# Attention layers in a decoder kernel: one early load cut in two, and the weight split moved within its turn

## The chip, the core and the metric

The kernel runs on one core of a Trainium2 chip. A core has five engines with queues of their own, which meet only through semaphores: TensorE (PE in the profile; PEld is its weight load), VectorE (DVE), ScalarE (ACT), GpSimd (POOL) and SyncE (SP), which here issues all the loads and stores. The metric is the device time of one execution in microseconds; lower is better.

## What is computed

A decoder over 16 sequences of 256 tokens of width 128: six layers of attention with a feed-forward part, then a cross-attention and a mixture of experts. The change lies in the six layers:

```python
def _linear_attn(q, k, v):
    q = jax.nn.softmax(q, axis=-1)
    k = jax.nn.softmax(k, axis=-2)
    context = jnp.einsum('bhnd,bhne->bhde', k, v)
    return jnp.einsum('bhnd,bhde->bhne', q, context)
...
for i in range(DEPTH):                      # 6 layers
    xn = _layernorm(x, ln1_w[i], ln1_b[i])
    q, k, v = heads(xn @ wq[i]), heads(xn @ wk[i]), heads(xn @ wv[i])
    x = merged(_linear_attn(q, k, v)) @ wo[i] + bo[i] + x
    xn = _layernorm(x, ln2_w[i], ln2_b[i])
    hdn = xn @ w1[i]
    x = jnp.where(hdn >= 0, hdn, LEAKY_SLOPE * hdn) @ w2[i] + x
```

## The kernel before

The 4096 tokens are 32 tiles of 128 rows. Four tiles are a group (`GT` = 4), so there are 8 groups; X holds all of them on chip. An item is one group in one layer, 48 in all. The attention is a pipeline of turns: in turn i, item i does its first norm, k, q, v and context, item i-1 its residual and second statistics, item i-2 its second norm, and item i-3 its feed-forward part. Each engine has a function `turn(i)` in which its share of the four items stands in a fixed order, written by hand; an engine works strictly in that order and waits at semaphores. Turns 0 to 3 are written out, turns 4 to 35 are two passes of a loop of 16 turns, turns 36 to 50 are written out again.

**The weights.** Products that feed k, q, v and the hidden layer are made in three parts from a high and a low half of each operand (`parts`, L1542 to L1544). So each layer's wk, wq, wv and w1 (`w_in`, 128 x 896) are split once: ScalarE copies the high half into `w_hi` (`split`, L902), VectorE subtracts it for `w_lo` (`split_low`, L1178). `split_layer(i)` says in which turn: half a layer ahead, in turns 4, 12, 20, 28 and 36 for layers 1 to 5. There ScalarE does it first in its turn, ahead of `leak` of item i-3 (L918), and VectorE ahead of `hidden` of item i-3 (L1173), behind the statistics `stats1(i + 1)`. Layer 0 is split ahead of turn 0.

**The end of a turn.** On TensorE: half of the down product (L1685), the transposes of `hat` of item i+1 (L1537), the other half, and the ctx_wo product (L1706). On ScalarE: `scaled` for item i-2 (y and y_hi, L909 and L911), then `scaled` for item i+1, once TensorE has turned its `hat`. On VectorE: qsum and qrec, the second statistics of item i-1 (L1161, L1167), the residual add of item i-3 (L1352), `ctx_wo` with the bias rows (L1358). On POOL: y_lo of item i-2 (L716), `qn` (L769), y_lo of item i+1, and then the second norm (L702 to L711) and, in the next turn, the first (L687 to L697).

**The start.** SP loads the first group's four tiles (`x_first`), the norms' weights, layer 0's weights, then the other 28 tiles and the bias rows (both counted in `x_rest`), layer 1's weights, and what later phases need. In turn 0 VectorE takes the first group's statistics, splits the low half of layer 0's weights, waits until `x_rest` is complete, scales the bias rows by 1/8 (L1299) and goes on to the second group's statistics.

Of the kernel before, what the change touches and what calls it, by code (L numbers as in the profile page):

```python
# [11 lines left out]
ALU = mybir.AluOpType  # L12
# [6 lines left out]
TILES = TOKENS // P  # L19
GT = 4  # L20
# [3 lines left out]
DEPTH, HEADS, FF = 6, 8, 512  # L24
# [135 lines left out]
def decoder_kernel(nc, a, out):  # L160
    x_tok = a["x"].rearrange("b (h p) d -> p (b h) d", p=P)
# [3 lines left out]
    with ExitStack() as ctx:  # L165
        def sb(name, shape, dt=F32):
            return ctx.enter_context(nc.sbuf_tensor(name, shape, dt))

        def sem(name):
            return ctx.enter_context(nc.semaphore(name))  # L170
# [3 lines left out]
        X = sb("X", [P, TILES, DIM])  # L174
# [75 lines left out]
        def own(name, shape, dt=F32):  # L250
            return phase.enter_context(nc.sbuf_tensor(name, shape, dt))
# [8 lines left out]
        bo_rows = own("bo_rows", [P, DEPTH * DIM])  # L260
# [132 lines left out]
            "down", "xhi", "moet", "ot", "res", "raw", "mv", "ve", "cen", "final")}  # L393
        spread_in = [sem(f"spread_in{n}") for n in range(SPREADS)]
        x_first, x_rest, x0_in, ln_in = sem("x_first"), sem("x_rest"), sem("x0_in"), sem("ln_in")
        wts_in = [sem("wts_in0"), sem("wts_in1")]
        ident_ok = sem("ident_ok")
        ln_turned, ln_ok = sem("ln_turned"), sem("ln_ok")
# [3 lines left out]
        s_whi, s_wlo, s_bo, s_leak = map(sem, ("s_whi", "s_wlo", "s_bo", "s_leak"))  # L402
# [8 lines left out]
        def tiles(i):  # L411

            g = i.slot(GROUPS)
            return slice(GT * g, GT * g + GT)
# [6 lines left out]
        def par(i):  # L421

            return i.off // GROUPS % 2
# [12 lines left out]
        def split_layer(i):  # L436

            n = i + GROUPS // 2
            return n if i.slot(GROUPS) == GROUPS // 2 and n.real else None
# [68 lines left out]
        def last(i, k):  # L508

            return i.reg is None and i.off == ITEMS + LAG - 1 - k  # L510
# [51 lines left out]
        def _(sp):  # L562
# [9 lines left out]
                sp.dma_start(w_2[n][:], a["L0_attn_w2"][bass.ds(l, 1)].rearrange("l (c k) n -> k (l c) n", k=P)).then_inc(wts_in[n], 16)  # L572

            load_weights(0, 0)
            sp.dma_start(X[:, GT:TILES, :], x_tok[:, GT:TILES, :]).then_inc(x_rest, 16)
            sp.dma_start(bo_rows[:], a["L0_attn_bo"].rearrange("(o l) d -> o (l d)", o=1).broadcast_to([P, DEPTH * DIM])).then_inc(x_rest, 16)
            load_weights(1, 1)
            sp.dma_start(X0[:], x_tok).then_inc(x0_in, 16)
# [314 lines left out]
        def _(act):  # L893
# [5 lines left out]
            def split(n):  # L899

                act.wait_ge(wts_in[par(n)], wts_value(n))
                act.activation(w_hi[par(n)][:], w_in[par(n)][:], ACT.Copy).then_inc(s_whi, GROUPS)  # L902
# [38 lines left out]
            def cross_blocks(i):  # L941

                if i.reg is None and i.off == 0:
                    act.wait_ge(cx["quad"], 4)
                act.wait_ge(cx["key"], i.done(KEY_STEPS))
                for h in range(QUAD):
                    ins = act.activation(keys[i.slot(2)][:, :, h, :], key_parts[:].bitcast(F32), ACT.Copy, scale=quad_rows[:, h:h + 1])
                ins.then_inc(cx["keys"], 1)
# [12 lines left out]
            def turn(i):  # L961
                n1, n2, n3 = i - 1, i - 2, i - 3
                if i.reg is None and i.off == 0:
                    split(i)
                    scaled(i, y, turn_a, 0, s_t1, s_y1, y1_hi, s_y1hi)
                if split_layer(i):
                    split(split_layer(i))
                if n3.real:
                    leak(n3, 0)
                if n1.real:  # L970
                    act.wait_ge(s_tq, n1.done())
                    act.activation(qn_t[:], turn_b, ACT.Copy).then_inc(s_qnt, 1)
                if n3.real:
                    leak(n3, 1)
                for job in drain_jobs(i, 0):
                    if job >= PLAIN_JOBS:
                        turn_weights_out(job)
                if i.real:
                    act.wait_ge(s_kmax, i.done())
                    for b in range(GB):  # L980
                        rows = slice(b * SEQ, (b + 1) * SEQ)
                        act.activation(kexp_t[:, rows], k_ps[:, rows], ACT.Exp, bias=nkmax[:, b:b + 1],  # L982
                                       accum_out=ksum[:, b:b + 1]).then_inc(s_kexp, 1)
                if n3.real:
                    leak(n3, 2)
                    leak(n3, 3)
                if last(i, 2):
                    cross_rows_out(first_group)
                for job in drain_jobs(i, 1):
                    if job >= PLAIN_JOBS:  # L990
                        turn_weights_out(job)
                if i.real:

                    act.wait_ge(s_qsh, i.done())
                    act.activation(v[:], qv_ps[:, :, 1, :], ACT.Copy).then_inc(s_v, 1)
                    act.wait_ge(s_tk, i.done())
                    act.activation(kexp[:].rearrange("p t n -> p (t n)"), turn_b, ACT.Copy).then_inc(s_kcopy, 1)
                    act.activation(qexp[:], qsh[:], ACT.Exp).then_inc(s_qexp, 1)
                if n2.real:
                    scaled(n2, y, turn_a, 2, s_t2, s_y2, y2_hi, s_y2hi)  # L1000
                for job in drain_jobs(i, 2):
                    if job >= PLAIN_JOBS:
                        turn_weights_out(job)
                if last(i, 2):
                    cross_queries_out(first_group)

                    act.wait_ge(s_wlo, ITEMS)
                    for buf in vals:
                        act.activation(buf[:].rearrange("p b (q n) -> p (b q) n", q=2),
                                       head_mask[:, 0:VCOLS // 2].unsqueeze(1).to_broadcast([P, 2 * GB, VCOLS // 2]),  # L1010
                                       ACT.Copy, scale=0.0).then_inc(cx["zero"], 1)
                if last(i, 0):
                    cross_queries_high(first_group)
                    stack_zeros(0)
                    cross_blocks(first_group)
                if (i + 1).real:
                    if n2.real:
                        act.wait_ge(s_y2lo, n2.done())
                    scaled(i + 1, y, turn_a, 0, s_t1, s_y1, y1_hi, s_y1hi)
# [116 lines left out]
        def _(dve):  # L1136
# [18 lines left out]
            def stats2(n):  # L1155

                if (n - 1).real:
                    dve.wait_ge(s_hat2, (n - 1).done())
                dve.wait_ge(s_x2, n.done())
                for t in range(GT):  # L1160
                    ins = dve.bn_stats(raw2[:, t, :], X[:, tiles(n), :][:, t, :])  # L1161
                ins.then_inc(s_raw2, 1)
                gathered = fixed(dve, n.done())
                dve.wait_ge(x_rest, 16)
                dve.wait_ge(s_raw2, gathered)
                for t in range(GT):
                    ins = dve.bn_aggr(mv2[:, t, :], raw2[:, t, :])  # L1167
                ins.then_inc(s_mv2, 1)
# [6 lines left out]
            def split_low(n):  # L1175

                dve.wait_ge(s_whi, split_done(n))
                dve.tensor_tensor(w_lo[par(n)][:], w_in[par(n)][:], w_hi[par(n)][:].bitcast(F32), ALU.subtract).then_inc(s_wlo, GROUPS)  # L1178
# [112 lines left out]
            def turn(i):  # L1291
                if i.reg is None and i.off == 0:
                    dve.wait_ge(x_first, 16)
                    stats1(i)
                    split_low(i)


                    dve.wait_ge(x_rest, 32)
                    dve.tensor_scalar(bo_rows[:], bo_rows[:], 1.0 / HEADS, None, ALU.mult).then_inc(s_bo, 1)  # L1299
                if (i + 1).real:  # L1300
                    stats1(i + 1)
                n1, n3 = i - 1, i - 3
                if split_layer(i):
                    split_low(split_layer(i))
                if n3.real:
                    hidden(n3, 0)
                if i.real:
# [39 lines left out]
                    dve.reciprocal(qrec[:], qsum[:]).then_inc(s_qrec, 1)  # L1347
                if n1.real:
                    stats2(n1)
                if n3.real:  # L1350
                    dve.wait_ge(s_w2, n3.done())
                    dve.tensor_tensor(X[:, tiles(n3), :], res_ps, X[:, tiles(n3), :], ALU.add).then_inc(s_x3, 1)  # L1352
                if i.real:
                    folded = fixed(dve, i.done())
                    dve.wait_ge(s_bo, 1)
                    dve.wait_ge(s_cwo, folded)
                    for b in range(GB):
                        ins = dve.scalar_tensor_tensor(ctx_wo[:, b, :], ctx_wo_ps[:, b, :], krec[:, b:b + 1], layer_cols(bo_rows, i),  # L1358
                                                       ALU.mult, ALU.add)
                    ins.then_inc(s_cwos, 1)  # L1360
# [598 lines left out]
```

## Time and profile before

| | us |
|---|---|
| median of three runs | 1180.66 (1180.48 to 1182.59) |
| the profiled execution | 1183.94 |
| its span in the profile | 1182.2 |
| TensorE busy | 1105.9 (94%) |
| VectorE busy | 865.2 (73%) |
| POOL busy | 755.2 (64%) |
| ScalarE busy | 700.1 (59%) |
| chain that ended last: TensorE, VectorE, issue | 66%, 15%, 6% |

The span is the part of the profiled execution between its first and last recorded instruction; 1.7 us lie around it. The shares are averages over three stages: the attention up to about 625 us, the cross-attention up to about 845 us, and the experts. A matmul's end is modelled, and consecutive matmuls overlap, so distances between starts say more than durations.

### The profile page before, as it was taken

What the parts mean: (1) busy time and instruction counts of PE and PEld (TensorE: products, weight loads), DVE (VectorE), ACT (ScalarE), POOL (GpSimd) and SP (SyncE); (2) the same over time, 40 slices, a digit from 0 to 9 for tenths busy, and PEclk for the clock granted to TensorE, in tenths of its full rate; (3) what the DMA queues carried; (4) which work ended last, traced back from release to release, by engine and by line L of the source; (5) the groups of instructions that cost most, each with busy time, mean ns of one, the idle gap of its engine ahead of it and who ended that gap; (6) DMA issues with size and microseconds to landing.
All of it is one profiled execution on the core that took longest, in us unless ns stands there. A gap on an engine that the chain in (4) does not pass through costs nothing.

```text
span 1182.2 us, 22468 instructions
## 1 busy us (share of the span) xinstructions
PE 1105.9 (94%) x7000; PEld 962.8 (81%) x7000; DVE 865.2 (73%) x2561; ACT 700.1 (59%) x1302; POOL 755.2 (64%) x811
## 2 busy tenths in 40 slices
PE   4899999999999999999999698998899999999996
PEld 3799989998998999899998587787677777877774
DVE  3778778777877877887878566675577777677764
ACT  3566666656666666666665545545566566656653
POOL 5778778777877877787876243441266556555664
PEclk8999999999999999999999899999999999999998
DMA  8400000010000000000000111111123333333431
GB/s 247 97 1 1 1 28 2 1 29 2 2 1 28 2 1 28 2 2 1 1 2 1 34 48 27 32 48 28 47 101 117 119 110 117 110 118 107 121 108 61
DMA packets 43771, 57.06 MB, mean 48 GB/s; under 512 B 6856, under 2 KB 20112, under 8 KB 43664
## 3 DMA queue, kind: packets, MB, share of 16 engines
q1 hardware_dynamic: 43664, 55.74, 15.8%
q8 instruction: 54, 0.88, 0.3%
q14 instruction: 53, 0.43, 0.1%
HBM read 46.80 MB, written 2.62 MB: 42 GB/s over the span
## 4 chain that ended last, share of the span: by engine, by line
PE 66%; DVE 15%; issue 6%; POOL 4%; ACT 3%; DMA 2%; SPq 1%; DVEq 0%; POOLq 0%; ACTq 0%
PE bank L1685 14%; PE bank L1542 9%; PE bank L1544 9%; PE bank L1543 8%; PE bank L1537 5%; PE bank L1675 4%; PE bank L1759 4%; PE bank L1661 3%; DVE bank L1499 3%; POOL gated L859 3%; DVE hmax L1373 2%; PE bank L1653 2%; DVE eh_lo L1510 2%; PE bank L1706 2%; PE bank L1749 1%
## 5 line engine op out<-in xcount | busy, mean ns | idle before, releaser
L859 POOL TENSOR_TENSOR gated<-silu,spread 128x512 f32<-128x512 f32 x128 | 165.0, 1291 | 130.7 <-ACT silu L1115 106.6
L716 POOL TENSOR_TENSOR y_lo<-y,y_hi 128x512 fp32r<-128x512 f32 x96 | 122.6, 1277 | 117.3 <-ACT y_hi L911 117.3
L1685 PE MATMUL bank<-w,hid 128*128 128x128 f32 x1536 | 186.8, 275 | 2.0 <-DVE hid L1173 1.4
L1685 PEld LDWEIGHTS bank<-w,hid 128*128 128x128 f32 x1536 | 178.9, 192 | 3.4 <-DVE hid L1173 2.2
L918 ACT ACTIVATE leaky<-bank 128x512 f32<-128x512 f32 x192 | 114.7, 598 | 88.8 <-PE bank L1544 81.6
L1510 DVE TENSOR_TENSOR eh_lo<-bank,eh_hi 128x512 fp32r<-128x512 f32 x136 | 93.4, 687 | 67.2 <-ACT eh_hi L1105 66.7
L1173 DVE TENSOR_TENSOR hid<-bank,leaky 128x512 f32<-128x512 f32 x192 | 129.6, 679 | 2.3 <-ACT leaky L918 1.9
L909 ACT ACTIVATE y<-bank,ln_cols 128x512 f32<-128x512 f32 x96 | 75.2, 784 | 83.1 <-PE bank L1537 81.7
L1115 ACT ACTIVATE silu<-bank 128x512 f32<-128x512 f32 x136 | 81.3, 598 | 68.7 <-PE bank L1544 66.8
L1542 PE MATMUL bank<-y_hi,w_hi 128*128 128x512 f32 x240 | 104.6, 436 | 10.8 <-POOL y_lo L716 4.4
L1105 ACT ACTIVATE eh_hi<-bank 128x512 fp32r<-128x512 f32 x136 | 81.3, 598 | 49.9 <-DVE bank L1499 46.3
L1499 DVE TENSOR_TENSOR bank<-gated,bank 128x512 f32<-128x512 f32 x128 | 88.5, 691 | 13.3 <-POOL gated L859 12.3
L1544 PE MATMUL bank<-y_lo,w_hi 128*128 128x512 f32 x240 | 95.4, 397 | 0.0
L1543 PE MATMUL bank<-y_hi,w_lo 128*128 128x512 f32 x240 | 94.8, 395 | 0.0
L1352 DVE TENSOR_TENSOR X<-bank,X 128x512 f32<-128x512 f32 x48 | 33.2, 691 | 63.9 <-PE bank L1685 63.9
L982 ACT ACTIVATE kexp_t<-bank,nkmax 128x256 f32<-128x256 f32 x96 | 44.6, 469 | 56.6 <-DVE nkmax L1309 56.6
L1542 PE MATMUL bank<-eh_hi,e_down_hi 128*128 128x512 f32 x136 | 57.9, 425 | 8.9 <-DVE eh_lo L1510 8.5
L1537 PE MATMUL bank<-ident,hat 128*128 128x128 f32 x384 | 58.6, 276 | 5.6 <-POOL hat L697 5.6
L911 ACT ACTIVATE y_hi<-y 128x512 fp32r<-128x512 f32 x96 | 60.5, 630 | 3.0
L1542 PEld LDWEIGHTS bank<-y_hi,w_hi 128*128 128x128 f32 x240 | 45.6, 190 | 19.5 <-DVE hid L1173 7.5
L1373 DVE TENSOR_REDUCE hmax<-bank 128x16 f32<-128x1024 f32 x32 | 37.3, 1206 | 32.1 <-PE bank L1729 32.1
L1759 PE MATMUL bank<-prob_t,vals 128*128 128x256 f32 x256 | 59.9, 381 | 0.0
(254 smaller groups left out, 3143.3 us busy)
## 6 DMA issues: line engine op xcount, KB each, us to landing
spread<-comb_rows SPq DMA_DIRECT2D x256, 128.0 KB, 2.9
q_stack<-qp_hi SPq DMA_DIRECT2D x64, 64.0 KB, 2.0
q_stack<-qp_lo SPq DMA_DIRECT2D x32, 64.0 KB, 2.0
out_x<-final SPq DMA_DIRECT2D x8, 256.0 KB, 2.8
w_in<-in_L_attn_w SPq DMA_DIRECT2D x6, 256.0 KB, 2.5
w<-in_L_attn_w SPq DMA_DIRECT2D x6, 256.0 KB, 3.4
ctx_rows<-in_ctx SPq DMA_DIRECT2D x1, 512.0 KB, 11.6
comb_rows<-comb_t SPq DMA_DIRECT2D x8, 64.0 KB, 1.6
```

Of the source, the lines that this page charges most:

```text
L716: pool.tensor_tensor(lo[:], y[:], hi[:].bitcast(F32), ALU.subtract).then_inc(s_lo, 1)
L859: pool.tensor_tensor(gated[:, at, :], silu[:, at, :], spread[:, p % SPREADS, :], ALU.mult).then_inc(mx["gated"], 1)
L918: act.activation(leaky[:, c % 2, :], hid_ps[c % 2], ACT.Copy, scale=LEAK).then_inc(s_leak, 1)
L1173: dve.tensor_tensor(hid[:, c, :], hid_ps[c % 2], leaky[:, c % 2, :], ALU.max).then_inc(s_lrelu, 1)
L1499: dve.tensor_tensor(eh_ps[:, at, :], scaled_gate[:, at, :], up_ps[:, at, :], ALU.mult).then_inc(mx["h"], 1)
L1510: dve.tensor_tensor(eh_lo[:, at, :], eh_ps[:, at, :], eh_hi[:, at, :].bitcast(F32), ALU.subtract).then_inc(mx["hlo"], 1)
L1537: ins = pe.transpose(dst[:, t * P:(t + 1) * P], src[:, t, :], ident[:])
L1542: pe.matmul(dst, w_hi, x_hi, start=start, stop=False)
L1543: pe.matmul(dst, w_lo, x_hi, start=False, stop=False)
L1544: return pe.matmul(dst, w_hi, x_lo, start=False, stop=stop)
L1685: ins = pe.matmul(res_ps[:, t, :], hid[:, c, t * P:(t + 1) * P], w_2[par(n3)][:, c, :], start=(c == 0), stop=(c == FC - 1))
L1759: ins = pe.matmul(sums[:, cols], vals[n.slot(2)][:, b, at:at + DIM], prob_t[p % PROBS][:, cols], start=(q == 0 and b == 0), stop=(q == XPA ...
```

## The change

The load of the other 28 tiles becomes two: four tiles (the second group) with a semaphore of their own, `x_second`, and then 24. VectorE waits for `x_second` before the second group's statistics and for `x_rest` one turn later; the scaling of the bias rows moves behind qrec, ahead of the first `ctx_wo`. In the turns that split weights, ScalarE does so between its two `scaled`, and VectorE between the second statistics and the residual add of item i-3.

```diff
+        x_second = sem("x_second")
...
-            sp.dma_start(X[:, GT:TILES, :], x_tok[:, GT:TILES, :]).then_inc(x_rest, 16)
+            sp.dma_start(X[:, GT:2 * GT, :], x_tok[:, GT:2 * GT, :]).then_inc(x_second, 16)
+            sp.dma_start(X[:, 2 * GT:TILES, :], x_tok[:, 2 * GT:TILES, :]).then_inc(x_rest, 16)
...
@@ ScalarE, turn(i)
-                if split_layer(i):
-                    split(split_layer(i))
                 if n3.real:
                     leak(n3, 0)
...
                     cross_blocks(first_group)
+                if split_layer(i):
+                    split(split_layer(i))
                 if (i + 1).real:
...
@@ VectorE, turn(i)
                     split_low(i)
+                    dve.wait_ge(x_second, 16)
+                if i.reg is None and i.off == 1:
                     dve.wait_ge(x_rest, 32)
-                    dve.tensor_scalar(bo_rows[:], bo_rows[:], 1.0 / HEADS, None, ALU.mult).then_inc(s_bo, 1)
                 if (i + 1).real:
                     stats1(i + 1)
                 n1, n3 = i - 1, i - 3
-                if split_layer(i):
-                    split_low(split_layer(i))
...
                     stats2(n1)
+                if split_layer(i):
+                    split_low(split_layer(i))
                 if n3.real:
                     dve.wait_ge(s_w2, n3.done())
...
+                if i.reg is None and i.off == 0:
+                    dve.wait_ge(x_rest, 32)
+                    dve.tensor_scalar(bo_rows[:], bo_rows[:], 1.0 / HEADS, None, ALU.mult).then_inc(s_bo, 1)
                 if i.real:
                     folded = fixed(dve, i.done())
                     dve.wait_ge(s_bo, 1)
```

VectorE at the start, before: BN_STATS and BN_AGGR are a group's statistics, w_lo the low half of layer 0's weights.

```order
L1146 BN_STATS raw<-X 128x6 x4
L1152 BN_AGGR mv<-raw 128x2 x4
L1178 TENSOR_TENSOR w_lo<-w_in,w_hi 128x896
L1299 TENSOR_SCALAR bo_rows<-bo_rows 128x768
L1146 BN_STATS raw<-X 128x6 x4
L1152 BN_AGGR mv<-raw 128x2 x4
L1309 TENSOR_REDUCE nkmax<-bank 128x2
L1318 TENSOR_REDUCE qmax<-bank 128x32
```

The same place of VectorE after the change:

```order
L1180 TENSOR_TENSOR w_lo<-w_in,w_hi 128x896
L1148 BN_STATS raw<-X 128x6 x4
L1154 BN_AGGR mv<-raw 128x2 x4
L1310 TENSOR_REDUCE nkmax<-bank 128x2
L1319 TENSOR_REDUCE qmax<-bank 128x32
L1321 TENSOR_TENSOR qsh<-bank,qmax 128x512
L1341 TENSOR_TENSOR ctx_m<-bank,head_mask 128x256
L1344 RECIPROCAL krec<-ksum 128x2
L1346 TENSOR_REDUCE qsum<-qexp 128x32
L1348 RECIPROCAL qrec<-qsum 128x32
L1358 TENSOR_SCALAR bo_rows<-bo_rows 128x768
L1364 SCALAR_TENSOR_TENSOR ctx_wo<-bank,krec,bo_rows 128x128 x2
```

The scaling of the bias rows went from ahead of the second group's statistics to right ahead of the first ctx_wo.

VectorE in the first turn of the loop, one that splits weights, before (from the statistics of the next item on):

```order
L1146 BN_STATS raw<-X 128x6 x4
L133 REGISTER_ALU
L1152 BN_AGGR mv<-raw 128x2 x4
L1177 REGISTER_ALU
L1178 TENSOR_TENSOR w_lo<-w_in,w_hi 128x896
L1172 ISA
L1173 TENSOR_TENSOR hid<-bank,leaky 128x512
L1309 TENSOR_REDUCE nkmax<-bank 128x2
```

The same turn after the change, from qrec on:

```order
L1348 RECIPROCAL qrec<-qsum 128x32
L1160 REGISTER_ALU
L1163 BN_STATS raw<-X 128x6 x4
L1169 BN_AGGR mv<-raw 128x2 x4
L1179 REGISTER_ALU
L1180 TENSOR_TENSOR w_lo<-w_in,w_hi 128x896
L1354 REGISTER_ALU
L1355 TENSOR_TENSOR X<-bank,X 128x512
L1364 ISA
L1364 SCALAR_TENSOR_TENSOR ctx_wo<-bank,krec,bo_rows 128x128 x2
```

w_lo went from ahead of hid to ahead of the residual add (X).

ScalarE in that turn, before:

```order
L902 ACTIVATE w_hi<-w_in 128x896
L915 ISA
L918 ACTIVATE leaky<-bank 128x512
L971 REGISTER_ALU
L972 ACTIVATE qn_t<-bank 128x512
```

And after:

```order
L911 ACTIVATE y<-bank,ln_cols 128x512
L913 ACTIVATE y_hi<-y 128x512
L903 ISA
L904 ACTIVATE w_hi<-w_in 128x896
L133 REGISTER_ALU
L911 ISA
L911 ACTIVATE y<-bank,ln_cols 128x512
L913 ACTIVATE y_hi<-y 128x512
```

w_hi went from the head of the turn to between its two y.

## Rows read from the trace of the kernel before

**Rows 1.** Busy time by stage: stretch, length, PE, PEld, DVE, ACT, POOL, clock, DMA, GB/s

```profile
51.38:625.00 573.62, 568.14 (x4254) 525.41 (x4253) 456.59 (x1388) 364.99 (x720) 450.46 (x492) 1.00 0.02 7
```

**Rows 2.** The chain of waits at the start: start, us, what

```profile
6.67 10.16 DMA bo_rows<-in_L_attn_bo
16.86 0.56 DVE bo_rows L1299
...
18.69 0.57 DVE nkmax L1309
...
20.63 0.60 ACT v L995
...
31.68 0.70 DVE qmax L1318
...
33.13 0.60 ACT v L995
...
43.22 0.60 ACT v L995
```

**Rows 3.** Timeline, end of turn 12: start, us, engine, line, operation [idle before <-releaser]

```profile
174.56 1.06 POOL L769 TENSOR_TENSOR qn<-qexp,qrec 128x512 f32<-128x512 f32 x1
...
174.95 0.38 DVE L1167 BATCH_NORM_AGGREGATE mv<-raw 128x2 f32<-128x6 f32 x4
...
174.96 0.78 ACT L909 ACTIVATE y<-bank,ln_cols 128x512 f32<-128x512 f32 x1 [1.71 <-PE bank L1537]
...
176.67 0.69 DVE L1352 TENSOR_TENSOR X<-bank,X 128x512 f32<-128x512 f32 x1 [1.34 <-PE bank L1685]
...
189.31 0.69 DVE L1352 TENSOR_TENSOR X<-bank,X 128x512 f32<-128x512 f32 x1 [1.34 <-PE bank L1685]
```

**Rows 4.** Timeline, turn 12 around the split

```profile
162.48 0.61 PE L1706 MATMUL bank<-w_o,ctx_m 128*128 128x128 f32 x4
...
164.99 1.04 POOL L707 TENSOR_TENSOR cen<-X,mv 128x512 f32<-128x512 f32 x1
...
165.06 1.92 DVE L1178 TENSOR_TENSOR w_lo<-w_in,w_hi 128x896 fp32r<-128x896 f32 x1
...
167.64 0.50 PE L1542 MATMUL bank<-y_hi,w_hi 128*128 128x512 f32 x1 [0.59 <-DVE hid L1173]
...
176.47 0.61 PE L1706 MATMUL bank<-w_o,ctx_m 128*128 128x128 f32 x4
```

**Rows 5.** Timeline, turn 0

```profile
8.57 0.95 ACT L902 ACTIVATE w_hi<-w_in 128x896 fp32r<-128x896 f32 x1 [2.72 <-DMA w<-in_L_attn_w]
...
9.62 1.09 DVE L1178 TENSOR_TENSOR w_lo<-w_in,w_hi 128x896 fp32r<-128x896 f32 x1 [3.52 <-ACT w_hi L902]
...
14.79 0.63 PE L1544 MATMUL bank<-y_lo,w_hi 128*128 128x512 f32 x1
...
17.52 0.28 PE L1544 MATMUL bank<-w_lo,y_hi 128*128 128x256 f32 x1
...
24.99 0.35 DVE L1347 RECIPROCAL qrec<-qsum 128x32 f32<-128x32 f32 x1
...
25.70 0.61 DVE L1358 SCALAR_TENSOR_TENSOR ctx_wo<-bank,krec,bo_rows 128x128 f32<-128x128 f32 x2 [0.35 <-PE bank L1706]
```

**Rows 6.** Timeline of PE, around turns 4 and 20

```profile
60.83 0.61 PE L1706 MATMUL bank<-w_o,ctx_m 128*128 128x128 f32 x4
...
73.96 0.61 PE L1706 MATMUL bank<-w_o,ctx_m 128*128 128x128 f32 x4
...
264.98 0.61 PE L1706 MATMUL bank<-w_o,ctx_m 128*128 128x128 f32 x4
...
267.50 0.49 PE L1542 MATMUL bank<-y_hi,w_hi 128*128 128x512 f32 x1 [1.92 <-issue]
...
280.65 0.61 PE L1706 MATMUL bank<-w_o,ctx_m 128*128 128x128 f32 x4
```

**Rows 7.** Busy time by stage, columns as in rows 1: the start

```profile
21.70:31.00 9.30, 8.16 (x32) 7.12 (x33) 3.89 (x15) 3.36 (x8) 5.91 (x7) 0.50 1.04 267
```

## The prediction

> **What bounds the kernel now.** I read the stage table first. From 51 to 625 us, the stretch in which the attention turns follow each other, TensorE is busy 568 of 574 us [rows 1]: the attention is TensorE's own time, and an edit can win there only where that engine still stops. There are two such kinds of place. The first is the start, where the pipeline fills. The chain of waits shows a transfer there, not an engine: the bias rows land 10.16 us after their issue, VectorE then scales them, and everything up to the first v on ScalarE (20.63) follows in a row [rows 2]. The second kind is the turn in which a layer's weights are split. A regular turn takes 12.64 us (the residual add of one turn to that of the next, 176.67 to 189.31 [rows 3]); turn 12, measured from one ctx_wo product to the next, takes 176.47 - 162.48 = 13.99, and inside it TensorE waits for VectorE's hid twice: the first of these rows shows 0.59 [rows 4]. The reader is to see that hid is late because w_lo (1.92) stands right before it on VectorE.
>
> **Edit 1: second group's rows on their own, bias rows later.** Before, VectorE ends its first w_lo at 9.62 + 1.09 = 10.71 and then waits for the bias rows until 16.86 [rows 2, 5]. Now it waits only for 256 KB that are issued right behind the first layer's weights. The last of those weights let ScalarE start at 8.57 [rows 5]; a transfer of the same size queued next lands, I estimate, between 9 and 11 us (no row shows this one). Even at 14 nothing would be late: the statistics of the second group take from the end of the scaling (16.86 + 0.56) to nkmax at 18.69, some 1.3 us [rows 2], and the next thing VectorE needs is the first k product, whose last part ends at 14.79 + 0.63 = 15.42 [rows 5]. So nkmax and the statistics go off the path, and the next bound is the end of the first q and v products: the last of them starts at 17.52 and takes 0.28, so qmax can start at 17.83. From qmax to v is 33.13 - 31.68 = 1.45 us in the following turn [rows 2]; v then starts at 19.28 instead of 20.63. **Gain 1.35 us.** Everything after v (kexp, the context product, ctx_m, qsum, qrec, qn, y_lo, the next k) hangs on v in the same order as before, so the 1.35 us travel on unchanged until TensorE is the bound, and from there to the end.
>
> The scaling of the bias rows (0.56) now stands between qrec and ctx_wo. qrec ends at 25.34 - 1.35 = 24.0; the rows landed at 16.83 before, and one more issue on SP ahead of them (0.4 to 0.9 us) leaves 6 us of room. ctx_wo could start at 24.35 and starts at 24.55: 0.2 us late on VectorE, which delays the third group's statistics by as much. POOL, which reads them, is still in y_lo then. I count it as nothing; without that cover it would cost at most the 0.56. The later wait for the rest of x at turn 1 is over before it is reached. Queued behind that wait is all of VectorE, so a late landing would show at once. On SP one issue is added, ahead of the bias rows and of layer 1's weights; those are first split in turn 4 at 61 us.
>
> **Edit 2: the split.** Five turns carry one (4, 12, 20, 28, 36). What each costs now, from the start of one ctx_wo product to the next against 12.64: turn 12: 1.35; turn 28 and turn 36 show the same 0.59 idle and the same 1.92 for w_lo, so 1.35 each; turn 4: 73.96 - 60.83 = 13.13, so 0.49; turn 20: 280.65 - 264.98 = 15.67, so 3.03, but there the loop jumps back and TensorE stands 1.92 us for its own instructions [rows 6], which stays. That leaves at most 1.1 for the split; TensorE's restart after the jump takes some of it, and I take 0.9. Together 0.49 + 3 x 1.35 + 0.9 = **5.4 us**.
>
> What the new places cost. ScalarE's w_hi (0.95 [rows 5]) goes in front of y1, where ScalarE idles 1.71 us until TensorE has turned hat [rows 3]: it fits, nothing waits. VectorE's w_lo goes between the second statistics (they end at 174.95 + 0.38 = 175.33) and the add at 176.67, an idle of 1.34 us that TensorE ends [rows 3]. How long it takes there depends on POOL. In turn 12 w_lo started 0.07 after POOL's cen and took 1.92, which I read as the rest of cen (0.97, to 166.03) and 0.95 of its own [rows 4]. At the new place POOL is in qn until 175.62 [rows 3], so w_lo would end near 175.62 + 0.95 = 176.57, inside the idle. Taken instead at 1.92 flat, it would end at 177.25, 0.58 late. Turn 12 says what 0.58 costs: 1.92 there cost TensorE 1.35, so 0.57 are absorbed [rows 4]. Both ends give nothing; only a longer hold costs, which is a rival below. I take zero.
>
> The Trainium skill, page "SBUF — State Buffer", section "Who interferes with whom", has this as an exclusive hold: of a VectorE operation with two SBUF inputs and a POOL operation that reads SBUF, the one that starts first keeps the port for its whole length and the other stands. By that rule the new w_lo takes about 1.24 and the sum is the same 5.4; by the flat 1.92 it needs the 0.57 of cover as well. The trace agrees: cen, which started first, kept its 1.04 us, and w_lo beside it took 1.92 [rows 4].
>
> **Sum.** 1.35 + 5.4 = 6.8 us. The profiled execution took 1183.94 with a span of 1182.2; it would take 1177.1 with a span of 1175.4. The median of the runs is 1180.66, 3.3 under the profiled one; less 6.8 it is **1173.9**.
>
> **Rivals.** *The clock at the start.* From 21.7 to 31.0 us the granted clock is 0.50, the lower level of 1.2 GHz [rows 7]; it fell after TensorE had stood between the first products and the first transposes (17.8 to 20.4). From v to v, the turn that lies mostly at the low level took 33.13 - 20.63 = 12.50, the next one, at 2.4 GHz, 43.22 - 33.13 = 10.09 [rows 2]. With kexp ready earlier the transposes follow the products directly and the idle after them is about 2.0 instead of 2.6 us. If the clock stays up, the same chain is 2.4 us shorter: 1171.5. Against it: the stretch is still thin, and the clock may fall a little later all the same. The Trainium skill, "TensorE: Matmul & The Clock Gate", Part 1, makes the lower level the state after idling and the upper one a release by sustained work, whose moment varies between runs of one kernel; by it either outcome can come. The fall after the idle agrees with it.
>
> *The second group lands no earlier.* If its packets share the engines with the 1.5 MB behind them, VectorE stands as long as before: 5.4 alone, 1175.2. So too if the low clock lasts further into turn 1 than before. Against it: it is issued first, on one queue.
>
> *The cost only moves.* If w_lo at its new place is held about 2 us past the add (two further POOL operations of 1.0 to 1.1), TensorE loses again some 1.4 per turn, and the start alone remains: 1179.3. For it: POOL's work around the end of the turn is dense. Against: POOL has finished qn and waits for ScalarE there.
>
> *Slower.* VectorE is let in only after three further POOL operations: 3.1 us late, 0.57 absorbed, 2.5 x 5 = 12.6 lost against 6.8 won: 1186.5. Five turns that lose 1.4 us each give all of the 6.8 back, and 1.9 each make it slower by 0.2%. Nothing in six w_lo rows shows a hold longer than one operation.
>
> **How the numbers follow.** Forecast 0.48, clock stays up 0.27, no gain at the start 0.09, the cost only moves 0.12, slower 0.04. A measurement of this kernel tells about 0.2% (2.4 us) from no change. Faster by more than that: 0.48 + 0.27 + 0.09 = 0.84; within it: 0.12; slower: 0.04. The range leaves out the last two cases: from 1171.5 less 1.5 for the spread of runs (2.1 between the three shown) to half of the split's gain lost with a run at the upper end: 1170.0 to 1178.0.
>
> **What would show it.** Right: VectorE's second statistics near 11 us, the first qmax near 17.8, v at 19.3; w_lo inside the idle before the add, lasting 1.0 to 1.3; split turns of 12.6 with no wait for hid; turn 20 at about 14.8. Wrong: a wait for x_second past 14 us, w_lo of 1.9 or more with a late add, or TensorE waiting for y_lo or hid in turns 4, 12, 20, 28, 36. A granted clock of 1.00 between 21 and 31 us would mean the first rival.

## The result, and the profile after

The changed kernel takes **1179.51 us** (median of 22 runs, 1174.18 to 1185.25), the kernel before 1185.04 in 22 runs, the three of the table ahead of the prediction among them (1180.48 to 1191.25): a ratio of **0.9942, 95% interval 0.9927 to 0.9957**. That is 6.9 us faster, between 5.1 and 8.7; the means lie 6.8 us apart, the medians 5.5. The prediction had the gain, 6.8 us, and missed the time: 1179.51 lies above its range of 1170.0 to 1178.0.

The profiled execution of the changed kernel took 1180.57 with a span of 1178.8, only 3.4 us less than that of before. First the place where the gain was forecast. Busy time by stage after the change, columns as in rows 1: the attention's stretch [rows 1], the start [rows 7], the turn in which the loop jumps back, and the handover to the experts.

```profile
21.70:31.00 9.30, 6.63 (x41) 5.50 (x40) 6.20 (x19) 4.05 (x10) 5.69 (x6) 0.89 0.92 254
51.38:625.00 573.62, 571.17 (x4280) 530.00 (x4280) 458.92 (x1396) 367.08 (x720) 451.44 (x495) 1.00 0.03 7
260.00:268.00 8.00, 6.07 (x30) 5.06 (x29) 3.99 (x14) 2.06 (x5) 6.72 (x8) 0.79 0.02 6
816.00:836.00 20.00, 16.17 (x64) 14.32 (x65) 7.51 (x14) 8.56 (x13) 0.00 (x0) 0.58 0.00 1
```

The reader is to see two things. TensorE is now busy 571.2 of these 573.6 us (568.1 before; the same stretch of time now reaches some 6.8 us further into the work). And the clock stands at 0.58 in a stretch of 20 us that neither edit touches; here is the same stretch of time in the kernel before, which holds its handover too:

```profile
816.00:836.00 20.00, 14.80 (x84) 12.83 (x82) 10.80 (x21) 8.29 (x17) 3.12 (x3) 0.91 0.04 11
```

The last nkmax of the attention starts at 608.46 against 615.25, 6.8 us earlier; the kernel before, then the changed kernel:

```profile
615.25 0.69 DVE L1309 TENSOR_REDUCE nkmax<-bank 128x2 f32<-128x512 f32 x1 [0.50 <-PE bank L1544]
```

```profile
608.46 0.69 DVE L1310 TENSOR_REDUCE nkmax<-bank 128x2 f32<-128x512 f32 x1 [0.52 <-PE bank L1550]
```

From there to the end of the execution it took 572.1 us after (1180.57 less 608.46) and 568.7 before (1183.94 less 615.25). So 3.4 us were given back in later stages whose code is the same.

**The start** (answers to rows 2 and 5). The chain of waits, after: the transfer of the bias rows is gone from it, and qmax follows the products.

```profile
16.12 0.21 PE bank L1549
17.55 0.70 DVE qmax L1319
18.28 0.70 DVE qsh L1321
19.00 0.60 ACT v L995
...
29.98 0.60 ACT v L995
...
40.07 0.60 ACT v L995
```

VectorE's timeline there, after:

```profile
9.60 1.09 DVE L1180 TENSOR_TENSOR w_lo<-w_in,w_hi 128x896 fp32r<-128x896 f32 x1 [3.66 <-ACT w_hi L904]
10.61 0.86 DVE L1148 BATCH_NORM_STATS2 raw<-X 128x6 f32<-128x128 f32 x4
11.58 0.38 DVE L1154 BATCH_NORM_AGGREGATE mv<-raw 128x2 f32<-128x6 f32 x4
15.31 0.69 DVE L1310 TENSOR_REDUCE nkmax<-bank 128x2 f32<-128x512 f32 x1 [3.35 <-PE bank L1550]
17.55 0.69 DVE L1319 TENSOR_REDUCE qmax<-bank 128x32 f32<-128x512 f32 x1 [1.55 <-PE bank L1550]
...
23.42 0.50 DVE L1358 TENSOR_SCALAR bo_rows<-bo_rows 128x768 f32<-128x768 f32 x1
```

The second group's statistics start at 10.61 with no wait, qmax at 17.55 (forecast 17.83), v at 19.00 (forecast 19.28, before 20.63). The next turn lasts 10.98 us from v to v where it took 12.50; the granted clock was down for a shorter time (0.89 over 21.7 to 31, before 0.50). The turn after it lasts 10.09 in both, so by the third v (40.07 against 43.22) the start has won 3.15 us.

**Turn 12** (answers to rows 3 and 4). Timeline, end of turn 12, after:

```profile
168.25 0.94 ACT L904 ACTIVATE w_hi<-w_in 128x896 fp32r<-128x896 f32 x1
...
169.65 1.07 POOL L771 TENSOR_TENSOR qn<-qexp,qrec 128x512 f32<-128x512 f32 x1
...
170.33 1.33 DVE L1180 TENSOR_TENSOR w_lo<-w_in,w_hi 128x896 fp32r<-128x896 f32 x1
...
171.75 0.69 DVE L1355 TENSOR_TENSOR X<-bank,X 128x512 f32<-128x512 f32 x1
...
184.39 0.69 DVE L1355 TENSOR_TENSOR X<-bank,X 128x512 f32<-128x512 f32 x1 [1.34 <-PE bank L1691]
```

w_lo took 1.33 and ended where the add's input was ready: the idle of 1.34 us, still there a turn later (184.39), was used up to the last tenth. The residual add ahead of this one starts at 159.10, so the split turn lasts 12.65 us, like any other; it was 13.99.

**Turn 20** (answers to rows 6). TensorE's timeline where the loop jumps back, after:

```profile
260.10 0.61 PE L1712 MATMUL bank<-w_o,ctx_m 128*128 128x128 f32 x4
262.64 0.70 PE L1548 MATMUL bank<-y_hi,w_hi 128*128 128x512 f32 x1 [1.94 <-issue]
263.14 0.63 PE L1549 MATMUL bank<-y_hi,w_lo 128*128 128x512 f32 x1
...
276.50 0.61 PE L1712 MATMUL bank<-w_o,ctx_m 128*128 128x128 f32 x4
```

From ctx_wo to ctx_wo the turn took 16.40 us where it took 15.67, the opposite of the forecast. The first products behind the jump show why: they took 0.70 and 0.63 instead of 0.49 and 0.39, at a clock of 0.79 (260 to 268; in the kernel before it stays at 1.00 behind the jump). The experiments below tell how often that comes.

### The profile page after: what moved, and what is told of

It reads as the page before. It is cut to its first block, busy times and chain, and to the rows that moved or that the text cites. A ratio compares the mean times of both kernels' runs of the same rounds, so it can differ in the third digit from the quotient of the medians.

```text
span 1178.8 us, 22471 instructions
## 1 busy us (share of the span) xinstructions
PE 1108.5 (94%) x7000; PEld 966.8 (82%) x7000; DVE 865.4 (73%) x2561; ACT 701.4 (59%) x1302; POOL 753.1 (64%) x811
## 4 chain that ended last, share of the span: by engine, by line
PE 69%; DVE 13%; issue 6%; POOL 5%; ACT 3%; DMA 1%; SPq 1%; DVEq 0%; POOLq 0%; ACTq 0%
PE bank L1691 14%; PE bank L1548 10%; PE bank L1550 9%; PE bank L1549 9%; PE bank L1543 5%; PE bank L1681 4%; PE bank L1765 4%; PE bank L1667 3%; DVE bank L1505 3%; POOL gated L861 3%; DVE hmax L1379 2%; PE bank L1712 2%; PE bank L1659 2%; DVE eh_lo L1516 2%; PE bank L1755 1%
## 5 line engine op out<-in xcount | busy, mean ns | idle before, releaser
L1681 PE MATMUL bank<-kexp,v 128*128 128x128 f32 x384 | 56.3, 290 | 3.1 <-ACT kexp L997 3.1
```

## The experiments

Two theories at the outset. **Theory 1:** the gain is the prediction's sum, bias rows 1.35 and split 5.4, and only the level was misjudged, since the level of a run follows TensorE's clock. **Theory 2, the rival:** the split brings less than was counted (turn 20 shows a loss), and the start makes up for it by a clock that stays up.

The level first, since it needs no kernel of its own. Every run shows its mean granted clock. Over the 85 runs of the kernel before that were taken beside the experiments, the time falls by 0.66 us for each 0.001 of clock (correlation -0.93); over the 22 of the changed kernel by 0.76 (-0.92). The fastest runs have a clock of 0.99 and the slowest 0.98. The table therefore also gives each mean carried to a clock of 0.985 at 0.7 us per 0.001. What makes the clock fall is a question for the last experiments.

| kernel | median, range (runs) | mean clock | mean | at 0.985 |
|---|---|---|---|---|
| before | 1186.92, 1179.22 to 1190.97 (85) | 0.9852 | 1185.76 | 1185.9 |
| changed kernel | 1179.51, 1174.18 to 1185.25 (22) | 0.9853 | 1179.17 | 1179.4 |
| start only | 1185.22, 1177.59 to 1188.56 (12) | 0.9846 | 1184.23 | 1183.9 |
| split only | 1180.27, 1176.09 to 1187.1 (12) | 0.9848 | 1181.34 | 1181.2 |
| load cut, bias early, split | 1183.97, 1175.06 to 1188.1 (12) | 0.9848 | 1181.69 | 1181.5 |
| bias late, one load, split | 1179.57, 1174.22 to 1183.74 (11) | 0.9849 | 1179.11 | 1179.0 |
| VectorE's split only | 1179.8, 1175.85 to 1182.8 (12) | 0.9860 | 1179.53 | 1180.2 |
| low half twice | 1186.38, 1179.23 to 1189.56 (12) | 0.9842 | 1185.00 | 1184.5 |

(One of twelve runs of "bias late" has a clock of 0.940 at 1182.13 us, far off the line, and is left out of its row. From the scatter about the line, a mean of 12 runs at equal clock is good to about 1 us.)

**The start alone, the split alone.**

```diff
 # start only: the changed kernel, the split put back
 ScalarE, turn(i):  + split(split_layer(i))      at the head
 VectorE, turn(i):  + split_low(split_layer(i))  ahead of hid
 # split only: the kernel before, the split moved as in the change
```

> Only the start is changed (second group's rows loaded on their own, bias rows scaled later); the weights are split where they were before. My theory: the start and the split give apart from each other. The first v comes near 19.0 to 19.3 us as in the changed kernel (20.63 before), the second v 1.4 to 3.2 us earlier than before's 33.13 (more than 1.4 only where the granted clock rises sooner), and the turns 12, 28 and 36 again take 13.99 instead of 12.64. The last nkmax of the attention lies 1.4 to 3.2 us before that of the kernel before (615.25). Ratio to before about 0.998. Rival: the start is worth nothing once TensorE is the bound; then the last nkmax lies at 615 as before, and all of the gain belongs to the split.

> Only the place of the split is changed; the start is that of the kernel before. My theory: the first v stays at 20.6 us; turns 12, 28 and 36 take 12.64 instead of 13.99, turn 4 loses its 0.5, so the last nkmax lies 4.5 to 5.4 us earlier than before at the same clock, ratio about 0.9955. Rival: the split's cost only moves (a late add, TensorE waiting for hid or y_lo): then the split turns stay above 13 us and the ratio is 0.999 or more.

Measured: ratios to the kernel before of 0.9992 [0.9968, 1.0017], which by itself tells nothing from no change, and 0.9963 [0.9936, 0.999]. At equal clock the start is worth 2.0 us and the split 4.7, together 6.7; the two at once are worth 6.5. (Against the 35 runs of the kernel before taken beside these two alone, 1.65 and 4.4.) In the profile of the start alone the last nkmax lies at 613.11, 2.1 us ahead of the kernel before, as expected. Turn by turn the split shows its parts. The excess of three turns around a split over three regular ones, from nkmax to nkmax, is 0.45, 1.34, 3.01, 1.32 and 1.32 in the start alone, and 0.0 in four of five in the split alone. So both edits do what the prediction says, and they add within the 1 us of such means, as theory 1 has it; the start alone is 0.65 above its term, a little of theory 2. The last nkmax of the split alone missed its expectation: 613.37, only 1.9 us earlier instead of 4.5 to 5.4, since the third v came 2.0 us later than in the kernel before (45.22 against 43.22) and turn 20 lost here too (3.69, with a clock of 0.57 at 268 to 272). Of ten profiles of kernels with the moved split, eight show 2.0 to 2.3 there, with a clock that stayed up: the predicted gain of 0.9 is real, and two of the ten lost it again to the clock behind the jump. The three profiles with the split at its old place show no such fall (3.01 to 3.04), too few to tell whether the new place makes it likelier.

**Which part of the start.** Both kernels have the split as well.

```diff
 # load cut, bias early: two loads, but VectorE waits and scales at the old place
 + dve.wait_ge(x_rest, 32)
 + dve.tensor_scalar(bo_rows[:], bo_rows[:], 1.0 / HEADS, None, ALU.mult)
   (ahead of the second group's statistics; both gone from behind qrec)
 # bias late, one load: 28 tiles in one transfer, scaling behind qrec
 + sp.dma_start(X[:, GT:TILES, :], ...).then_inc(x_second, 16)
```

> The changed kernel, but VectorE scales the bias rows at the old place, ahead of the second group's statistics, and so waits there for all loads: of the start only the cut of the load is left. My theory: the bias rows' landing is the wait, so the first v is back at 20.6 to 21.2 us (one more load ahead of them), and the start's gain is gone. Rival: the cut of the load alone brings the second group's work forward; then v stays near 19.0.

> The changed kernel, but the other 28 tiles come in one load again, and VectorE waits for that load ahead of the second group's statistics; the bias rows are scaled late as in the changed kernel. It shows when 28 tiles land. My theory: they land after 13 us; from 15.3 us on the statistics would push nkmax and then qmax back: with a landing at 15.5 the statistics end near 16.8, nkmax at 17.5, qmax at 18.2 and v at 19.6, half of the start's gain. Rival A: they land before 14 us, v stays at 19.0, and the cut was not needed. Rival B: they land with the bias rows near 16.8, and v is at 20.3 or later.

Measured: with the load cut alone v starts at 21.57, no earlier than before; its time at equal clock, 1181.5, is that of the split alone. VectorE's timeline shows the old wait for the bias rows. The second timeline is of the kernel without the cut and with the bias rows late:

```profile
17.81 0.56 DVE L1302 TENSOR_SCALAR bo_rows<-bo_rows 128x768 f32<-128x768 f32 x1 [7.00 <-DMA bo_rows<-in_L_attn_bo]
18.29 0.86 DVE L1148 BATCH_NORM_STATS2 raw<-X 128x6 f32<-128x128 f32 x4
```

```profile
16.01 0.87 DVE L1147 BATCH_NORM_STATS2 raw<-X 128x6 f32<-128x128 f32 x4 [5.37 <-DMA X<-in_x]
...
17.97 0.69 DVE L1318 TENSOR_REDUCE qmax<-bank 128x32 f32<-128x512 f32 x1
```

With one load the statistics wait until 16.01, yet qmax starts at 17.97 and v at 19.42, 0.4 us behind the changed kernel's 17.55 and 19.00, and the time is the same within what can be told (1179.0 against 1179.4). The start's gain is the moved scaling; the cut of the load adds at most these 0.4 us at the first v.

**VectorE's split only.**

```diff
 # the changed kernel, ScalarE's part put back
 ScalarE, turn(i):  + split(split_layer(i))   at the head; gone from between the two scaled
```

> The changed kernel with one part undone: ScalarE splits the weights at the head of the turn again, as before, and VectorE keeps w_lo at its new place. My theory: only VectorE's w_lo stood in the way, ScalarE's move is worth nothing, so turns 4, 12, 28 and 36 stay at 12.64 us with no wait for hid, and the time at equal clock is that of the changed kernel within 0.5 us. Rival: w_hi (0.95 us) ahead of ScalarE's leaky delays hid as w_lo did; then each of the five turns loses some 0.4 us, 2 us in all.

Measured: turns 4, 12, 28 and 36 stay at 12.64 (excess -0.06 to 0.0). The mean at equal clock is 0.8 us above the changed kernel's, which the spread of 12 runs (standard deviation 2.2) doesn't tell from nothing. ScalarE's move brought nothing that the turns show: the wait was VectorE's w_lo.

**How much room the new place has.**

```diff
 + dve.tensor_tensor(ctx_t..., w_in[at][:], w_hi[at][:], ALU.subtract)   # right behind split_low
```

> The changed kernel with the low half of the split computed twice (the second result goes to a tile that is overwritten unread), so that VectorE enters the residual add of each split turn late by one more subtraction, about 1.0 us. The first w_lo of turn 12 ends at 171.66 and the add starts at 171.75, so nothing is left of the idle. Theory: 0.57 us are absorbed, as turn 12 of the kernel before showed, and some 0.4 to 0.5 us are lost in each of five turns, 2 to 2.5 us in all. Rival A: nothing is absorbed at the new place: 1.0 us and more per turn, 5 us or more. Rival B: the add has far more room than I counted and the turns stay at 12.64.

Measured: 5.1 us more than the changed kernel at equal clock, as much as the split had won. The profile shows where: excess of turns 4, 12, 28, 36 of 0.56, 0.30, 0.29 and 1.48, and about half a us in turn 20 (2.66), 3.1 us in all, where 2 to 2.5 were expected. The rest of the difference in the means, 2 us, this profile can't place; in other executions more turns may take the form of turn 36, 1.2 us each, which no profile here shows. The two forms of a late second subtraction (into `ctx_t`) are in this profile, and they show how VectorE and POOL hold each other up. Turn 4, in which VectorE starts first by 0.09:

```profile
71.40 1.08 DVE L1354 TENSOR_TENSOR ctx_t<-w_in,w_hi 128x896 f32<-128x896 f32 x1
71.49 2.14 POOL L718 TENSOR_TENSOR y_lo<-y,y_hi 128x512 fp32r<-128x512 f32 x1 [0.96 <-ACT y_hi L913]
```

Turn 12, VectorE, then POOL, then a weight load of TensorE:

```profile
173.15 1.08 DVE L1354 TENSOR_TENSOR ctx_t<-w_in,w_hi 128x896 f32<-128x896 f32 x1
174.15 0.68 DVE L1357 TENSOR_TENSOR X<-bank,X 128x512 f32<-128x512 f32 x1
```

```profile
173.14 2.25 POOL L718 TENSOR_TENSOR y_lo<-y,y_hi 128x512 fp32r<-128x512 f32 x1 [0.86 <-ACT y_hi L913]
```

```profile
175.44 0.19 PEld L1550 LDWEIGHTS bank<-y_hi,w_hi 128*128 128x128 f32 x1 [0.31 <-POOL y_lo L718]
```

Turn 36:

```profile
479.97 2.17 DVE L1354 TENSOR_TENSOR ctx_t<-w_in,w_hi 128x896 f32<-128x896 f32 x1
482.06 0.68 DVE L1357 TENSOR_TENSOR X<-bank,X 128x512 f32<-128x512 f32 x1
```

```profile
479.87 1.32 POOL L718 TENSOR_TENSOR y_lo<-y,y_hi 128x512 fp32r<-128x512 f32 x1 [0.86 <-ACT y_hi L913]
```

In turns 4 and 12 VectorE takes its 1.08 and POOL 2.14 and 2.25, where its y_lo takes 1.28 elsewhere; in turn 36 POOL started 0.10 earlier, takes 1.32, and VectorE 2.17. The add is due one turn of 12.64 behind the one before it, at 173.32 in turn 12 (160.68 before) and at 480.04 in turn 36 (467.40 before); it is 0.83 and 2.02 us late. The turns lose 0.30 and 1.48, so some 0.5 us are absorbed, near the 0.57 that the prediction took from turn 12 of before, which is another place in the turn. In turn 12 not all of the loss is the add's: a weight load of TensorE also waits 0.31 us for the y_lo that was held. The Trainium skill, "SBUF — State Buffer", section "Who interferes with whom", has it so: whichever starts first keeps the shared port for its whole instruction. Turns 4 and 36 agree, one in each direction; in turn 12 the starts lie 0.01 us apart, POOL's ahead, so that only the durations tell which one held the other.

**TensorE kept busy at the start, and later.** The prediction's first rival, and the spread, are about the clock. These kernels give TensorE products of the identity to do while it waits; nobody reads them.

```diff
 + def keep_warm(at, n):
 +     for _ in range(n):
 +         pe.matmul(bank[:, at, 0:P], ident[:], ident[:], start=True, stop=True)
 # busy start: 10 ahead of the first turned hat, 6 behind it, 6 behind the turned kexp, 3 ahead of qn
 # busy late: 16 between attention and cross stage, 8 ahead of the first turned xb
```

> The changed kernel with matmuls of the identity put into TensorE's idle time of the first two turns (10 ahead of the first transposes, 6 ahead of the first k, 6 behind the turned kexp, 3 ahead of the first turned qn), their results unread. It asks whether the low clock of the start follows from TensorE's idling. Theory: matmuls of the first k run at the upper level (0.39 us instead of 0.63), the granted clock stays at 1.00 between 20 and 24 us, and v of the first turn starts at 17.5 to 18.5 instead of 19.0; all later places come 1.5 to 3 us earlier. Rival: the clock is low at the start whatever TensorE does, and the added matmuls only stand in the way: same time or up to 1 us later.

> The changed kernel with matmuls of the identity in two later idle times of TensorE: 16 in the 5.5 us between the attention and the cross stage, 8 in the 2.7 us ahead of the first turned xb (818.6), results unread. In the profile the clock was 0.50 for 4 and for 16 us behind these two. Theory: the run-to-run spread of some 10 us is the low clock that follows such idling; with the engine busy the clock stays up there, the mean clock of the executions rises from 0.985 to about 0.99, the times move 3 to 6 us down and their spread shrinks. Rival: the moment of the low clock does not depend on what TensorE does just before; then mean, clock and spread stay (mean 1179.2, clock 0.985) or the added matmuls cost up to 2 us.

Measured: 1175.24 (1172.16 to 1177.48, 6 runs) and 1177.93 (1176.08 to 1179.7, 10 runs). With the busy start the durations of the first products are those of the upper level at once (0.47 and 0.39 us where they took 0.76 and 0.63; the granted clock reads 1.00 there in both profiles), v starts at 17.33 and 27.61: 1.7 and 2.4 us ahead of the changed kernel, and the median lies 4.3 us lower, at a mean clock of 0.988. The fall of the clock is put off in its profile, not gone: 0.66 from 32 to 36 us, and at the third v (38.96 against 40.07) only 1.1 us of the 2.4 is left. So this profile places about a quarter of the 4.3 at the start. With the busy later stages the spread falls from 11.1 to 3.6 us and the mean clock rises to 0.989, as the theory had it; the mean time falls by only 1.4 us, less than the 3 to 6 expected. The handover to the experts, busy time by stage as above, busy late:

```profile
816.00:836.00 20.00, 16.31 (x111) 14.55 (x110) 11.16 (x33) 10.72 (x17) 1.94 (x3) 1.00 0.00 0
```

1.00 where the changed kernel had 0.58. Filling two waits of TensorE kept the clock up there and took away two thirds of the spread, which is what the theory asked for: the clock falls behind such waits, and that makes most of the spread. From the last nkmax to the end it took 567.4 us (1177.5 less 610.08), 4.7 less than the changed kernel's profiled execution, whose clock stood at 0.50 for 16 us there.

```diff
 # busy in both: 10, 10, 6 at the start, 4 ahead of qn in turns 1 and 2; 20 and 10 later
 # busy more: and 2 in each turn of the cross stage ahead of the turned hmax
```

> The changed kernel with TensorE kept busy with matmuls of the identity at the start (10, 10, 6, then 4 ahead of the turned qn of turns 1 and 2) and in the two later idle times (20 and 10), results unread: the two experiments before this one together, a version meant to beat both kernels. Theory: the gains add, since each removes a low clock in another place: about 4 us from the start and 2 to 3 us from the handover of the groups, so 1172 to 1174 in the median, a mean clock of at least 0.99, and runs that lie within 5 us of each other where those of the changed kernel lay within 11. Rival: what is gained at the start is lost again because the clock falls later instead (as at 32 us and at 668 us in the two experiments): then no better than the busy start alone, 1175.2.

> The kernel of e9_busy_both with two more matmuls of the identity in every turn of the cross stage, ahead of the turned hmax, where TensorE waits some 0.7 us for VectorE. Theory: the falls of the clock between 660 and 780 us come of these waits; filled, they go, and the time falls by another 1 to 2 us. Rival: the waits are too short to matter and the two matmuls (0.25 us each at the upper level) delay the turned hmax in some turns: the same time as e9_busy_both or up to 2 us more.

Measured: 1171.19 (1170.3 to 1173.46) and **1168.30 (1167.87 to 1169.53)**, five runs each; ratios to the kernel before 0.9857 [0.9831, 0.9883] and 0.9838 [0.9812, 0.9864]. Both beat both kernels. The clock of the last is 0.996 to 0.997, its runs lie within 1.7 us, and its waits of some 0.7 us in the cross stage did matter: another 2.9 us, more than the theory had. Of the first kernel's profile two falls are gone in the second's: 704 to 712 (0.61 and 0.96 in slices of 4 us) and, where the cross stage ends, 816 to 828 (0.69, 0.50, 0.53). Busy time by stage, busy more (the changed kernel's profile had 0.84, 0.50 and 0.81 in the three slices from 656 on); of all its slices only the last ones, from 1156 on, show a lower clock:

```profile
650.00:690.00 40.00, 35.82 (x236) 30.91 (x235) 21.70 (x71) 19.72 (x37) 11.69 (x14) 1.00 0.18 44
816.00:836.00 20.00, 16.23 (x94) 13.52 (x93) 9.14 (x47) 13.04 (x20) 3.33 (x4) 1.00 0.06 19
```

**The change measured with TensorE kept busy.**

```diff
 # the kernel before, and the split alone, with every keep_warm of "busy more"
```

> The kernel before with all the added matmuls of e10_busy_more, so that the clock stays up in both kernels and the change is measured without the spread that the clock makes: this run less e10_busy_more (1168.3) is what the change is worth. Theory: the split is worth 5.4 (turn 4: 0.46, 12, 28 and 36: 1.34 each, 20: 1.0), as predicted; the start is worth more than the 1.35 predicted, because here the first products no longer set it: v of the first turn starts at 17.3 in e10_busy_more, and with the bias rows' wait it should stay near 20.6, so 3.3. Together 8.7: 1177.0. Rival: the predicted sum holds at a clock that stays up: 6.8, 1175.1. Second rival: only the split is worth something, the start being covered by the products: 5.4, 1173.7.

> The kernel before with the split alone moved (e2_split_only), again with all the added matmuls of e10_busy_more. It parts the sum: e11_before_busy less this run is the split, this run less e10_busy_more (1168.3) the start. Theory: split 5.4 and start 3.3, so 1171.6. Rival: split 5.4 and start 1.35, so 1169.7. If the split were worth only half, as the cost would move in some turns, this run would lie 2.7 us under e11_before_busy.

Measured: 1180.15 (1178.96 to 1181.05, 9 runs) and 1174.95 (1174.18 to 1175.33, 6 runs), against 1168.30 with the whole change. **The split is worth 5.2 us, the start 6.65.** Together 11.85, more than the 6.9 of the change without them. (The 1168.30 comes from another chip; the kernel before, taken beside each, agrees there at equal clock, 1186.3 and 1186.4.) The split is the forecast 5.4 to within 0.2. The start is twice the 3.3 that I expected here, and both expected times were missed by over 3 us. The chain of waits of the kernel before with the added products tells why:

```profile
6.67 10.25 DMA bo_rows<-in_L_attn_bo
16.95 0.56 DVE bo_rows L1299
...
18.77 0.58 DVE nkmax L1309
...
21.57 2.56 PE bank L1538 x12
...
33.57 0.60 ACT v L995
```

While VectorE waits for the bias rows, TensorE has nothing to turn, and the clock falls in spite of the added products (16 to 28 us):

```profile
16.00:28.00 12.00, 7.38 (x40) 6.95 (x40) 5.72 (x20) 4.14 (x9) 3.89 (x5) 0.72 1.03 278
```

The mean clocks show it too: 0.993 in these two kernels, 0.996 with the whole change. And 2.56 us of the chain are the added products themselves (L1538 is their line), which at the low clock stand in front of the context product. With the whole change and the same products the clock stays at 1.00 there, and the chain reads:

```profile
15.86 0.70 DVE qmax L1319
16.59 0.70 DVE qsh L1321
17.31 0.60 ACT v L995
...
27.60 0.60 ACT v L995
```

Against the split alone (v at 20.41 and 33.16) that is 3.1 us at the first v and 2.46 more in the turn behind it. The prediction priced a clock that stays up, its first rival, at 2.4. So 6.65 is what the start is worth in a kernel with these products, which cost time where the bias rows still come first; without them it is 2.0. The remaining 1.1 of the 6.65 were not traced to a place; from the last nkmax on, the profile of the split alone takes 1.9 us longer, with a low clock at its end that lasts some 4 us longer.

## Why the prediction was right on the gain and wrong on the time

**The level, the step that failed.** "The median of the runs is 1180.66, 3.3 under the profiled one; less 6.8 it is 1173.9", and the range's "1.5 for the spread of runs (2.1 between the three shown)". Three runs within 2.1 us were read as the level of the kernel. 85 further runs give 1186.92 in the median and 11.8 us between the ends; of all triples among them only 3 in 100 have a median as low as 1180.66. So the base was 4.4 to 6.3 us too low (1185.04 in the 22 runs, 1186.92 in the 85): less 6.8 these give 1178.2 and 1180.1, around the measured 1179.51. The range failed by the same term, with 1.5 for a spread of over 11. The profiled execution, at 1183.94, came nearer, and by luck, as it is one run: less 6.8 it gives 1177.1, inside the range and 2.4 from the result. The clue stood in the profile: stretches at the lower clock in stages far from the change, behind waits of TensorE, which need not be the same ones in every run. What the clock costs from one run to the next shows in the runs; that it follows TensorE's waits was shown by the added products.

**The split, 5.4.** Right, with one term that depends on the run. Turns 4, 12, 28 and 36 lost their 0.46, 1.34, 1.34 and 1.33 in every profile with the moved split, but for the one with the doubled subtraction; 4.7 us were measured at equal clock, 5.2 with TensorE kept busy. Turn 20's 0.9 is there in eight of ten profiles with the moved split (0.7 to 1.0) and turned into a loss of 0.7 in two, by a low clock behind the jump. The w_lo at the new place took 1.33 in four of the five turns where I had 0.95 behind the end of qn, 1.24 in all; it fits with less than 0.1 us to spare. That 0.58 late would still "give nothing" was taken from another place in the turn; doubling the subtraction bears it out, nearly: some 0.5 us are absorbed.

**The start, 1.35.** The mechanism was right (bias rows off the path, the products next), the size too small: 1.63 at the first v in the pair of profiles, 2.0 us at equal clock (1.65 against the runs taken beside it alone). Part of the first rival came on top: the clock stayed low for a shorter time, and the second turn was 1.5 us shorter in the profile. The rival came nearly in full, 2.2 of 2.4, only with TensorE kept busy (10.28 us from the first v to the second, where the kernel before took 12.50).

**Where the sum was lucky.** In the pair of profiles two errors cancel: the start gave 3.15 by the third v instead of 1.35, and turn 20 lost 0.7 instead of winning 0.9, and the last nkmax came the forecast 6.8 us earlier. At equal clock too the start is above its term (2.0) and the split below (4.7), both within the 1 us that these means are good to.

**The other rivals.** The cost did not move: with w_lo at its new place the split turns take 12.65 us. A hold of more than one POOL operation was not seen, even with two subtractions in a row. And the second group's transfer was there in time (its statistics start at 10.61 with no wait); with one load for all, v comes only 0.4 us later.

## What to carry to other kernels

Before a forecast of a fraction of a per cent is put on a level, ask how far the runs of the kernel lie apart and read the clock of each: where the time follows the clock, three runs that agree are not the level. When an operation is moved away from a busy neighbour, look at what that neighbour holds at the new place; doubling the operation there shows the room that is left. And where TensorE's clock falls behind its waits, filling them with unread products can be worth as much as taking waits away: 11 us on the changed kernel, 2.9 of them in waits of some 0.7 us, and 6 on the kernel before (1185.88 to 1180.15); the change itself is worth 7.

## What was not expected of the hardware

The clock of TensorE fell to 0.50 behind waits as short as 2.7 us (ahead of the first turned xb at 818.6) and stayed there for 16 us in one execution; behind the same wait of 2.7 us in the kernel before it was down for less than a quarter of that (0.80 and 0.77 in two slices of 4 us). With products whose result nobody reads it stood at 1.00 through these stretches: the mean clock of the executions rose from 0.985 to 0.996, the runs drew together from 11 to 1.7 us, and the time fell by 11.2 us. The Trainium skill, "TensorE: Matmul & The Clock Gate", Part 1, has the lower level as the default that activity releases; the runs agree. Over the runs of one kernel 0.001 of mean clock goes with 0.66 us (kernel before) to 0.76 us (changed kernel).
